# Four-network attention kernel on one core: attention in steps of two heads instead of one

## The chip, the core and the metric

The kernel runs on one core of a Trainium2 chip. The time is the device time of one execution, in microseconds (us). A core has five engines that run side by side and meet at semaphores: PE (TensorE, matrix products into PSUM), DVE (VectorE), ACT (ScalarE), POOL (GpSimd) and SP (SyncE, here the queue that starts most loads). In the profile PEld is PE's weight load, which overlaps its products. PSUM has eight banks. An engine takes its own instructions strictly in the order in which they are written.

## What is computed

Four layers in sequence on x of shape 8 x 112 x 512, with a context of 8 x 375 x 256. Layers 0, 1 and 3 are attention plus an MLP; layer 2 is a memory read with a gate. The attention part of layers 1 and 3, cut to what matters (mask is over the 375 keys, 16 heads of 64):

```python
q = layernorm(x) @ Wq * scale
k, v = split(media @ Wkv)
sim = einsum('bhid,bhjd->bhij', q, k)
sim = where(media_mask, sim, neg_inf)
out = einsum('bhij,bhjd->bhid', softmax(sim), v)
x = x + tanh(attn_gate) * (out @ Wo)
```

Layer 0 has a causal self-attention (112 x 112 per head, 16 heads of 32) and a cross-attention without a mask (112 x 375, 16 heads of 16). Layer 2 has one head without a mask.

## The kernel before

Everything stays in SBUF; weights come in blocks, are split by POOL into a high and a low part, and PE multiplies in three passes (high-high, high-low, low-high). Five attentions run one after the other between the dense stages: att_self (112 keys, causal), att_c0 (375 keys, no mask), att_1, att_2 (one head, no mask) and att_3 (375 keys, key mask). A **step** is one head of one batch element: 128 steps in four of them, 8 in att_2. Each engine has its own `attention(a)` loop over the steps, and only semaphores tie them together.

What happens to one head `s`:

- PE, `scores` (the products are L755, written for two heads at once, s and s+1, in even steps) into PSUM bank 3 + s % 2. So two banks hold one pair of scores, and the next pair waits for them.
- DVE, the minimum over the keys (scores are negated, so this is the softmax maximum). With a mask it is L1314, which adds the mask, writes `masked_t` in SBUF (two buffers) and gives the minimum; it signals `maxed`. Without a mask (att_c0, att_2) it is L1318, which only reduces.
- ACT, L988: exp with the row sum, from `masked_t`, or without a mask straight from the PSUM bank; it signals `exped`. Into one of `NPROB` = 3 buffers `probs_t`.
- DVE, one step later: reciprocal of the sum (L1321) and the scaling of the probabilities (L1325).
- PE, two steps later (`LAG` = 2), `turn`: three transposes (L766) into PSUM; ACT copies them to SBUF (L1006). One step later again, every fourth step, `weigh` (L809) multiplies four heads by the values.

PE's wait ahead of new scores says which of the two signals frees the bank:

```python
740:                     pe.wait_ge(a.maxed if a.mask else a.exped, s)
```

In att_1 and att_3 the keys and values of the coming heads are projected inside the same loop, one unit at a time. `projected(a, s)` says which units belong to step s: a K unit (keys of two heads, 6 products 128x376) in every even step, two pairs ahead of its use; V units (values of four heads) in two parts, part 0 with 12 products 128x256 and part 1 with 6. With `first` = -1 and `second` = 1, V units stand in odd steps. In att_c0 a K unit serves 8 heads and a V unit 16.

Each unit, and each tile of the dense stages, goes to one of three PSUM banks (`POOL` = 3), taken in turn. `begin_tile` makes PE wait until the tile three places earlier is emptied:

```python
529:                 if n >= POOL:
531:                     w, count = plan.order[n - POOL]
532:                     pe.wait_ge(emptied[w], count)
```

A V tile is emptied by ACT (the copy L979). A K tile is read first by ACT (high part, L972) and then by DVE, which subtracts the high part (L1281) and only then signals that the bank is empty. DVE does that one step after PE's, behind the scaling of that step. The order on every engine is the order in which these loops are written.

Of the kernel before, what the change touches and what calls it, by code (L numbers as in the profile page):

```python
# [29 lines left out]
F32 = mybir.dt.float32  # L30
# [3 lines left out]
ALU = mybir.AluOpType  # L34
# [23 lines left out]
NPROB = 3  # L58
# [112 lines left out]
class Attention:  # L171


    def __init__(self, name, nh, nk, group, outgroup, mask, k_heads, v_heads, sem):
# [6 lines left out]
        self.quad = min(4, nh)  # L181
        self.turn_w = max(group, self.chunks) * S
# [14 lines left out]
def build(nc, xT, ctxF, ctxK, kmask, tt, ttT, pos, walls, vecs, gates, consts, outT):  # L197
    ctx = ExitStack()
    with ctx:
# [89 lines left out]
        masked_t = sb("masked_t", [S, 2, S2])  # L289
# [6 lines left out]
        masked_s = [masked_t[:, i, :] for i in range(2)]  # L296
# [199 lines left out]
        def projected(a, s):  # L496
# [29 lines left out]
        def _(pe):  # L526
# [190 lines left out]
            def scores(a, s):  # L717
# [20 lines left out]
                if s >= 2:  # L738

                    pe.wait_ge(a.maxed if a.mask else a.exped, s)  # L740
# [91 lines left out]
            def attention(a):  # L832
                for s in range(a.steps + LAG + 2):
                    if s < a.steps:
                        if a is att_2 or s % 2 == 0:
                            scores(a, s)
                        for unit in projected(a, s):
                            project(a, *unit)
                        if a is att_self and s % 2 == 0 and s // NH + 1 < B:
                            values(s // NH + 1, s % NH // 8, s % 8 // 2)  # L840
# [58 lines left out]
        def _(act):  # L899
# [81 lines left out]
            def attention(a):  # L981
                for s in range(a.steps + LAG):
                    if s < a.steps:
                        act.wait_ge(a.maxed, s + 1)
                        if s >= NPROB:
                            act.wait_ge(a.turned, s - NPROB + 1)
                        src = masked_s[s % 2][:, 0:a.nk] if a.mask else s_bank(s)[:, 0:a.nk]
                        nc.scalar.activation(probs[s % NPROB][:, 0:a.nk], src, ACT.Exp, scale=-1.0,  # L988
                                             bias=nmin[:, s % NPROB:s % NPROB + 1],
                                             accum_out=rsum[:, s % NPROB:s % NPROB + 1]).then_inc(a.exped, 1)  # L990
                        for unit in projected(a, s):
                            project(a, *unit)
# [6 lines left out]
                    t = s - LAG  # L999
                    if t >= 0 and t % a.group == a.group - 1:  # L1000
# [133 lines left out]
        def _(dve):  # L1134
# [157 lines left out]

            def attention(a):
# [3 lines left out]
                wide = a.nk + a.nk % 2  # L1297
                for s in range(a.steps + LAG + 2):
                    r = s - 1
                    if s < a.steps:  # L1300
                        b, h = s // a.nh, s % a.nh
                        col = nmin[:, s % NPROB:s % NPROB + 1]
                        dve.wait_ge(a.scored, s + 1)
                        if a.mask:
                            if a.mask == "keys" and h == 0:

                                dve.wait_ge(a.mask_in[b % 2], 16 * (b // 2 + 1))
                                nc.vector.tensor_scalar(maskf[:, b % 2, :], mask8[:, b % 2, :], -BIG, BIG,
                                                        ALU.mult, ALU.add).then_inc(a.masked, 1)
                                dve.wait_ge(a.masked, b + 1)  # L1310
                            if s >= 2:
                                dve.wait_ge(a.exped, s - 1)
# [14 lines left out]
                    if a is att_self and 0 <= r < a.steps and r % 8 == 7 and r // NH + 1 < B:  # L1327
                        values(r // NH + 1, r % NH // 8)
# [432 lines left out]
```

## Time and profile before

| | us |
|---|---|
| median of 3 runs | 2151.87 (2148.35 to 2154.09) |
| the profiled execution, its own time | 2153.12 |
| its span, first to last instruction | 2151.3 |
| PE busy | 1999.6 (93%) |
| DVE busy | 1179.8 (55%) |
| ACT busy | 852.6 (40%) |
| POOL busy | 887.9 (41%) |

The profile follows one execution. Its page gives busy times, slices and the costliest groups; its views give busy times per stretch, the waits (who waited for whom), the chain of work that ended last, and a timeline of single instructions. A time such as 1060.95 is counted from the span's start. The granted clock of TensorE is 1.00 at 2.4 GHz and 0.50 at 1.2 GHz; a stretch between the two has seen both. The ends of matmuls are modelled, so two starts are the better measure of how fast PE goes on.

### The profile page before, as it was taken

The page shows a single profiled execution, that of the slowest core. Times are in us where ns is not written, and L with a number is a line of the kernel's source. Part 1 is how long each engine was busy: PE and PEld are TensorE (multiplying, and loading weights), DVE is VectorE, ACT ScalarE, POOL GpSimd, SP SyncE. Part 2 cuts the span into 40 slices and gives each one's busy share as a digit, 9 for nine tenths or more (in the row PEclk, how much of TensorE's full clock was granted, in tenths as well). Part 3 has the DMA queues.
Part 4 walks back from the last instruction along what each step waited for, and adds up shares of the span by engine and source line. Part 5 has one row for each costly group of instructions (what it writes and reads, how often), then busy time and mean ns, then how long its engine had stood idle before and what let it go on. Part 6 is the DMA issues. An engine that isn't in the chain of part 4 may idle for free.

```text
span 2151.3 us, 35629 instructions
## 1 busy us (share of the span) xinstructions
PE 1999.6 (93%) x12588; PEld 1694.3 (79%) x12588; DVE 1179.8 (55%) x3046; ACT 852.6 (40%) x2198; POOL 887.9 (41%) x1037
## 2 busy tenths in 40 slices
PE   4999897988889999999999999998878999998998
PEld 3865586766679999888888887996547888887898
DVE  6778766566555245354666645422165666664422
ACT  2026525565422112125666633322234666661321
POOL 3340302114048899974121126881043121103785
PEclk9999698897789999999999999999999999999999
DMA  3110100001013333331000022332131000001232
GB/s 120 40 55 2 45 8 15 9 21 50 3 43 105 117 108 114 122 103 36 14 20 12 12 83 69 108 108 75 67 102 42 9 18 12 22 2 40 88 109 83
DMA packets 38191, 118.87 MB, mean 55 GB/s; under 512 B 6169, under 2 KB 10265, under 8 KB 38017
## 3 DMA queue, kind: packets, MB, share of 16 engines
q1 hardware_dynamic: 31408, 107.92, 16.2%
q10 hardware_dynamic: 6608, 8.68, 1.4%
q8 instruction: 103, 1.69, 0.3%
q14 instruction: 72, 0.58, 0.1%
HBM read 114.75 MB, written 1.84 MB: 54 GB/s over the span
## 4 chain that ended last, share of the span: by engine, by line
PE 81%; DVE 9%; POOL 5%; issue 2%; ACT 2%; DMA 1%; DVEq 0%; SPq 0%; ACTq 0%; POOLq 0%
PE psum L544 15%; PE psum L545 13%; PE psum L546 13%; PE psum L755 8%; PE psum L766 7%; PE psum L809 6%; PE psum L537 4%; PE psum L660 4%; PE psum L662 4%; PE psum L661 4%; POOL wl L1603 3%; DVE rstd L1196 1%; DVE xc L1211 1%; POOL wh L1595 1%; PE psum L823 1%
## 5 line engine op out<-in xcount | busy, mean ns | idle before, releaser
L1603 POOL TENSOR_TENSOR wl<-raw,wh 128x256 fp32r<-128x256 f32 x656 | 517.7, 821 | 13.7
L1595 POOL TENSOR_SCALAR wh<-raw 128x1024 fp32r<-128x1024 f32 x164 | 183.7, 1120 | 459.5 <-PE psum L546 205.2
L544 PE MATMUL psum<-nh,wh 128*128 128x448 f32 x904 | 347.2, 384 | 14.5 <-DVEq L1379 7.8
L545 PE MATMUL psum<-nl,wh 128*128 128x448 f32 x904 | 336.9, 373 | 0.0
L546 PE MATMUL psum<-nh,wl 128*128 128x448 f32 x904 | 336.0, 372 | 0.0
L988 ACT ACTIVATE probs_t<-masked_t,nmin 112x375 f32<-112x375 f32 (+1 forms) x384 | 207.2, 540 | 129.8 <-DVE nmin L1314 113.3
L766 PE MATMUL psum<-cst,probs_t 112*125 112x112 f32 (+1 forms) x1304 | 240.5, 291 | 16.3 <-DVE probs_t L1325 16.2
L766 PEld LDWEIGHTS psum<-cst,probs_t 112*125 112x125 f32 (+1 forms) x1304 | 196.3, 194 | 59.0 <-DVE probs_t L1325 25.4
L1325 DVE TENSOR_SCALAR probs_t<-probs_t,rinv 112x376 f32<-112x376 f32 (+1 forms) x520 | 218.0, 419 | 18.5
L1451 DVE TENSOR_TENSOR hid_l<-scr,hid_h 128x448 fp32r<-128x448 f32 x108 | 94.1, 871 | 229.0 <-ACT hid_h L1063 228.4
L1314 DVE CUSTOM_DVE_ANT_0 masked_t<-psum,maskf 112x375 f32<-112x375 f32 x256 | 139.3, 545 | 124.4 <-PE psum L755 123.9
L544 PEld LDWEIGHTS psum<-nh,wh 128*128 128x128 f32 x904 | 174.9, 194 | 36.7 <-issue 12.5
L1006 ACT COPY probsT_t<-psum 125x336 f32<-125x336 f32 (+1 forms) x424 | 190.3, 449 | 26.9 <-PE psum L766 25.1
L545 PEld LDWEIGHTS psum<-nl,wh 128*128 128x128 f32 x904 | 174.6, 193 | 19.3 <-issue 4.9
L546 PEld LDWEIGHTS psum<-nh,wl 128*128 128x128 f32 x904 | 174.1, 193 | 14.7
L660 PE MATMUL psum<-hid_h,wh 128*128 128x448 f32 x432 | 157.9, 366 | 0.0
L662 PE MATMUL psum<-hid_h,wl 128*128 128x448 f32 x432 | 157.3, 364 | 0.0
L661 PE MATMUL psum<-hid_l,wh 128*128 128x448 f32 x432 | 157.2, 364 | 0.0
L1595 POOL TENSOR_SCALAR ctxh<-raw 128x750 fp32r<-128x750 f32 x24 | 19.8, 824 | 311.3 <-PE psum L546 189.7
L809 PE MATMUL psum<-probsT_t,v 125*64 125x112 f32 (+1 forms) x2304 | 141.9, 276 | 1.6 <-ACT probsT_t L1006 1.6
L1318 DVE TENSOR_REDUCE nmin<-psum 112x1 f32<-112x375 f32 x136 | 73.8, 544 | 106.1 <-PE psum L755 76.3
L809 PEld LDWEIGHTS psum<-probsT_t,v 125*64 125x64 f32 (+1 forms) x2304 | 118.5, 134 | 13.3 <-ACT probsT_t L1006 2.4
(178 smaller groups left out, 3854.8 us busy)
## 6 DMA issues: line engine op xcount, KB each, us to landing
raw<-in_walls SPq DMA_DIRECT2D x183, 512.0 KB, 3.5
raw<-in_ctxF SPq DMA_DIRECT2D x24, 375.0 KB, 3.0
ctxb<-in_ctxF ACTq DMA_DIRECT2D x8, 375.0 KB, 3.8
ctxt<-in_ctxK ACTq DMA_DIRECT2D x8, 375.0 KB
x<-in_xT ACTq DMA_DIRECT2D x2, 896.0 KB, 11.6
outT<-x SPq DMA_DIRECT2D x2, 896.0 KB, 5.8
mask<-in_kmask ACTq DMA_DIRECT2D x16, 41.0 KB, 2.6
vself<-in_tt SPq DMA_DIRECT2D x1, 448.0 KB, 6.8
```

The lines of the kernel that those rows point to most:

```text
L544: nc.tensor.matmul(out, ah, bh, start=(i == 0), stop=False)
L545: nc.tensor.matmul(out, ah, bl, start=False, stop=False)
L546: last = nc.tensor.matmul(out, al, bh, start=False, stop=(i == n - 1))
L660: nc.tensor.matmul(out, w[0][:, blk], ah, start=(i == 0), stop=False)
L661: nc.tensor.matmul(out, w[0][:, blk], al, start=False, stop=False)
L662: last = nc.tensor.matmul(out, w[1][:, blk], ah, start=False, stop=(i == nt - 1))
L766: last = nc.tensor.transpose(t_bank(g)[0:a.kw, o:o + S], probs[s % NPROB][:, c * a.kw:(c + 1) * a.kw], ident[0:S, 0:S])
L809: last = nc.tensor.matmul(pv_bank[o:o + w, col * S:(col + 1) * S], v1[0:KEYS, slot, c, ov:ov + w], pT, start=(c == 0), stop=(c == CH - 1))
L988: nc.scalar.activation(probs[s % NPROB][:, 0:a.nk], src, ACT.Exp, scale=-1.0, bias=nmin[:, s % NPROB:s % NPROB + 1], accum_out=rsum[:, s % ...
L1325: nc.vector.tensor_scalar(pr, pr, rinv[:, r % NPROB:r % NPROB + 1], None, ALU.mult)\
L1595: nc.gpsimd.tensor_scalar(high, src, 1.0, 1.0, ALU.mult, ALU.mult).then_inc(split_h, 1)
L1603: last = nc.gpsimd.tensor_tensor(low[cut], src[cut], high[cut].bitcast(F32), ALU.subtract)
```

## The change

The loops of all engines go by pairs of heads (`pair` = 2; 1 in att_2).

- DVE: first the two minima of pair n, then, for pair n-1, one reciprocal for both heads, two scalings, the subtractions of its K units, and the output.
- att_c0 takes the masked form of the minimum too, with a mask of zeros, so that its exp reads `masked_t` and PE's scores wait for `maxed` in all of them but att_2, whose own branch returns earlier.
- `masked_t` has four buffers (`NMASK`), laid over free space; `probs_t` has six.
- PE: scores of pair n, projections of both its heads, then `weigh` and after it both `turn`s, of pair n-2. `LAG` still is 2, now in pairs.
- ACT: both exps, then the copies of the projections, then the copies of the turned heads.
- V units of att_1 and att_3 move: `first` from -1 to 1, `second` from 1 to 2.

The diff, without unchanged surroundings:

```diff
-NPROB = 3
+NPROB = 6
+NMASK = 4
...
+        self.pair = min(2, nh)
...
-        masked_t = sb("masked_t", [S, 2, S2])
+        masked_t = at("masked_t", [S, NMASK, S2], F32, o_s + 2 * 4 * 8 * S)
...
-            first = {att_c0: -4}.get(a, -1)
-            second = {att_c0: -1}.get(a, 1)
+            first = {att_c0: -4}.get(a, 1)
+            second = {att_c0: -1}.get(a, 2)
             if s == -1:
-                return [("K", i, 0) for i in range(a.k_slots - 1)] + [("V", 0, 0)] + ([("V", 0, 1)] if second < 0 else [])
+                return [("K", i, 0) for i in range(a.k_slots - 1)] + ([("V", 0, 0), ("V", 0, 1)] if second < 0 else [])
...
-                    pe.wait_ge(a.maxed if a.mask else a.exped, s)
+                    pe.wait_ge(a.maxed, s)
...
# PE
-                for s in range(a.steps + LAG + 2):
-                    if s < a.steps:
-                        if a is att_2 or s % 2 == 0:
-                            scores(a, s)
-                        for unit in projected(a, s):
-                            project(a, *unit)
...
-                    if 0 <= s - LAG < a.steps:
-                        turn(a, s - LAG)
-                    w = s - LAG - 1
-                    if 0 <= w < a.steps and w % a.quad == a.quad - 1:
-                        weigh(a, w // a.quad)
+                pairs, wide = a.steps // a.pair, a.quad // a.pair
+                for n in range(pairs + LAG + 2):
+                    heads = range(a.pair * n, a.pair * n + a.pair)
+                    if n < pairs:
+                        scores(a, heads[0])
+                        for s in heads:
+                            for unit in projected(a, s):
+                                project(a, *unit)
...
+                    w = n - LAG - 1
+                    if 0 <= w < pairs and w % wide == wide - 1:
+                        weigh(a, w // wide)
+                    if 0 <= n - LAG < pairs:
+                        for s in heads:
+                            turn(a, s - LAG * a.pair)
...
# ACT
-                for s in range(a.steps + LAG):
-                    if s < a.steps:
+                pairs = a.steps // a.pair
+                for n in range(pairs + LAG):
+                    heads = range(a.pair * n, a.pair * n + a.pair)
+                    for s in heads if n < pairs else ():
                         act.wait_ge(a.maxed, s + 1)
                         if s >= NPROB:
                             act.wait_ge(a.turned, s - NPROB + 1)
-                        src = masked_s[s % 2][:, 0:a.nk] if a.mask else s_bank(s)[:, 0:a.nk]
+                        src = s_bank(s)[:, 0:a.nk] if a is att_2 else masked_s[s % NMASK][:, 0:a.nk]
...
+                    for s in heads if n < pairs else ():
                         for unit in projected(a, s):
                             project(a, *unit)
...
# DVE
+            def smallest(a, s):
...
+                dve.wait_ge(a.scored, s + 1)
+                if s >= NMASK:
+                    dve.wait_ge(a.exped, s - NMASK + 1)
...
+                m = {"causal": causal, "keys": maskf[:, b % 2, :], None: maskf[:, 0, :]}[a.mask]
+                nc.vector.tensor_tensor_reduce(out=masked_s[s % NMASK][:, 0:a.nk], in0=s_bank(s)[:, 0:a.nk],
...
+                for n in range(pairs + LAG + 3):
+                    if n < pairs:
+                        for s in range(a.pair * n, a.pair * n + a.pair):
+                            smallest(a, s)
+                    late = range(a.pair * (n - 1), a.pair * n) if 0 < n <= pairs else ()
+                    if late:
+                        own = slice(late[0] % NPROB, late[0] % NPROB + a.pair)
+                        dve.wait_ge(a.exped, late[-1] + 1)
+                        nc.vector.reciprocal(rinv[:, own], rsum[:, own]).then_inc(a.recip, 1)
+                        dve.wait_ge(a.recip, n)
+                    for r in late:
                         pr = probs[r % NPROB][:, 0:wide]
                         nc.vector.tensor_scalar(pr, pr, rinv[:, r % NPROB:r % NPROB + 1], None, ALU.mult)\
                             .then_inc(a.scaled, 1)
...
+                    for r in late:
...
                         for unit in projected(a, r):
                             project(a, *unit)
```

How the rows stand, at two places. Line numbers of the changed kernel are 3 higher on PE (L758 are the scores, L769 the transposes, L812 `weigh`) and differ on DVE (L1320 the minimum, L1340 the reciprocal, L1344 the scaling, L1291 the subtraction for a K bank).

PE in att_1, one pair in the middle of the stage, before (ctxh,kvwh 128x376 opens a K unit, kvwh,ctxh 125x256 opens a V unit, `emptied_act` and `emptied_dve` are the waits of `begin_tile`):

```order
L755 MATMUL psum<-kk,qd 112x376 [waits cross1_maxed,emptied_dve]
L755 MATMUL psum<-kk,qd 112x376 x3
L755 MATMUL psum<-kk,ql 112x376 x2
L544 MATMUL psum<-ctxh,kvwh 128x376 [waits emptied_act,split_l]
...
L766 MATMUL psum<-cst,probs_t 125x112 [waits cross1_probs_out,cross1_scaled]
L766 MATMUL psum<-cst,probs_t 125x112 x2
L809 MATMUL psum<-probsT_t,v_73 64x112 [waits cross1_out,emptied_act,cross1_probs_out]
L809 MATMUL psum<-probsT_t,v_73 64x112 x11
L544 MATMUL psum<-kvwh,ctxh 125x256 [waits emptied_dve,split_l]
```

The same place now:

```order
L758 MATMUL psum<-kk,qd 112x376 [waits cross1_maxed,emptied_dve,split_l]
L758 MATMUL psum<-kk,qd 112x376 x3
L758 MATMUL psum<-kk,ql 112x376 x2
L547 MATMUL psum<-ctxh,kvwh 128x376 [waits emptied_act,split_l]
...
L547 MATMUL psum<-kvwh,ctxh 125x256 [waits emptied_dve,split_l]
...
L812 MATMUL psum<-probsT_t,v_73 64x112 [waits cross1_out,emptied_act,cross1_probs_out]
L812 MATMUL psum<-probsT_t,v_73 64x112 x11
L769 MATMUL psum<-cst,probs_t 125x112 [waits cross1_probs_out,cross1_scaled]
L769 MATMUL psum<-cst,probs_t 125x112 x2
```

The V unit moved up: it stood behind three transposes (and, in every second pair, `weigh`), and stands right behind the K unit of the same pair. The tile three places ahead of it is a K tile in both: before, that of the pair before, with a step and more in between; now that of the pair before too, with only this pair's scores and K unit in between.

DVE in att_1, before, from one subtraction for a K bank (L1281) to the next (`out_group` is left out):

```order
L1281 TENSOR_TENSOR kk<-psum,kk 128x376 [waits cross1_k_high,tile_ready]
...
L1314 ISA masked_t,nmin<-psum,maskf 112x375 [waits cross1_exped,cross1_scored]
L1314 ISA nmin 112x1
L1321 RECIPROCAL rinv<-rsum 112x1 [waits cross1_exped]
L1325 TENSOR_SCALAR probs_t<-probs_t,rinv 112x376 [waits cross1_recip]
L1314 ISA masked_t,nmin<-psum,maskf 112x375 [waits cross1_exped,cross1_scored]
L1314 ISA nmin 112x1
L1321 RECIPROCAL rinv<-rsum 112x1 [waits cross1_exped]
L1325 TENSOR_SCALAR probs_t<-probs_t,rinv 112x376 [waits cross1_recip]
L1281 TENSOR_TENSOR kk_92<-psum,kk_92 128x376 [waits cross1_k_high,tile_ready]
```

The same stretch now:

```order
L1291 TENSOR_TENSOR kk_92<-psum,kk_92 128x376 [waits cross1_k_high,tile_ready]
...
L1320 ISA masked_t,nmin<-psum,maskf 112x375 [waits cross1_exped,cross1_scored]
L1320 ISA nmin 112x1
L1320 ISA masked_t,nmin<-psum,maskf 112x375 [waits cross1_exped,cross1_scored]
L1320 ISA nmin 112x1
L1340 RECIPROCAL rinv<-rsum 112x2 [waits cross1_exped]
L1344 TENSOR_SCALAR probs_t<-probs_t,rinv 112x376 [waits cross1_recip]
L1344 TENSOR_SCALAR probs_t<-probs_t,rinv 112x376
L1291 TENSOR_TENSOR kk<-psum,kk 128x376 [waits cross1_k_high,tile_ready]
```

One reciprocal is gone, and both minima stand ahead of what belongs to the pair before. The subtraction before was that of a K unit of the step just past, behind one minimum of the same pair; now it is that of the pair before, behind both minima of the next pair.

## Rows read from the trace of the kernel before

**Rows 1.** The page, busy time, share of the span and instructions of PE.

```profile
PE 1999.6 (93%) x12588; PEld 1694.3 (79%) x12588; DVE 1179.8 (55%) x3046; ACT 852.6 (40%) x2198; POOL 887.9 (41%) x1037
```

**Rows 2.** Busy time by stretch: att_self, att_c0, att_1, att_2, att_3.

```profile
core 0: us, PE busy (x) PEld busy (x) DVE busy (x) ACT busy (x) POOL busy (x), PEclk, DMA share, GB/s
137.00:262.00 125.00, 116.25 (x801) 69.61 (x799) 105.03 (x582) 76.86 (x295) 21.92 (x29) 0.87 0.10 29
...
340.00:587.00 247.00, 215.70 (x1740) 171.14 (x1740) 154.05 (x455) 140.34 (x408) 51.56 (x61) 0.82 0.07 21
992.00:1258.00 266.00, 265.99 (x2367) 236.28 (x2366) 180.35 (x621) 172.25 (x492) 43.67 (x49) 1.00 0.06 14
1487.00:1541.00 54.00, 40.17 (x185) 26.65 (x186) 11.04 (x32) 14.69 (x35) 0.00 (x0) 0.97 0.27 84
1660.00:1932.00 272.00, 272.00 (x2426) 241.17 (x2424) 184.05 (x637) 176.65 (x505) 43.71 (x49) 1.00 0.05 14
```

**Rows 3.** Waits of PE in att_c0 (338 to 587): who for whom, us, times, longest.

```profile
PE psum L755 <- ACT probs_t L988: 23.6, 34, 1.7
PE psum L766 <- DVE probs_t L1325: 8.5, 11, 2.5
```

**Rows 4.** Chain that ended last: start us, us, what; weigh in att_c0 and att_1.

```profile
445.63 1.27 PE psum L809 x24
452.66 1.27 PE psum L809 x24
...
1045.75 1.30 PE psum L809 x24
1054.51 1.30 PE psum L809 x24
```

**Rows 5.** Timeline in att_1: start us, us, engine line op out<-in xcount [idle before].

```profile
1058.47 0.36 DVE L1308 TENSOR_SCALAR maskf<-mask 112x375 f32<-112x375 uint8 x1 [1.80 <-PE psum L755]
...
1060.52 0.42 DVE L1325 TENSOR_SCALAR probs_t<-probs_t,rinv 112x376 f32<-112x376 f32 x1
...
1060.85 0.54 DVE L1281 TENSOR_TENSOR kk<-psum,kk 128x376 fp32r<-128x376 f32 x1
...
1060.95 0.59 PE L755 MATMUL psum<-kk,qd 64*112 64x376 f32 x4
...
1061.76 0.55 DVE L1314 CUSTOM_DVE_ANT_0 masked_t<-psum,maskf 112x375 f32<-112x375 f32 x1 [0.37 <-PE psum L755]
...
1062.23 0.16 DVE L1321 RECIPROCAL rinv<-rsum 112x1 f32<-112x1 f32 x1
...
1062.35 0.61 ACT L988 ACTIVATE probs_t<-masked_t,nmin 112x375 f32<-112x375 f32 x1 [0.30 <-DVE nmin L1314]
1062.42 0.42 DVE L1325 TENSOR_SCALAR probs_t<-probs_t,rinv 112x376 f32<-112x376 f32 x1
...
1062.78 0.48 PE L766 MATMUL psum<-cst,probs_t 112*125 112x112 f32 x3
```

**Rows 6.** Timeline in att_c0.

```profile
458.55 0.76 PE L755 MATMUL psum<-kk,qmx 32*112 32x376 f32 x6 [0.82 <-ACT probs_t L988]
...
459.35 0.55 DVE L1318 TENSOR_REDUCE nmin<-psum 112x1 f32<-112x375 f32 x1 [0.62 <-PE psum L755]
...
459.93 0.57 ACT L988 ACTIVATE probs_t<-psum,nmin 112x375 f32<-112x375 f32 x1 [1.10 <-DVE nmin L1318]
...
460.50 0.43 ACT L1006 COPY probsT_t<-psum 125x336 f32<-125x336 f32 x1
...
460.91 0.57 ACT L988 ACTIVATE probs_t<-psum,nmin 112x375 f32<-112x375 f32 x1
```

**Rows 7.** Chain that ended last, att_1: three transposes.

```profile
1057.42 0.32 PE psum L766 x3
```

**Rows 8.** Timeline of PE in att_c0 while the granted clock was low.

```profile
346.59 1.28 PE L755 MATMUL psum<-kk,qmx 32*112 32x376 f32 x6 [0.18 <-ACT probs_t L988]
...
348.70 2.46 PE L809 MATMUL psum<-probsT_t,v 125*32 125x112 f32 x24
```

More of the change, by code:

```diff
@@ L288, in build @@
         o_a = place[0]
-        masked_t = sb("masked_t", [S, 2, S2])
+        masked_t = at("masked_t", [S, NMASK, S2], F32, o_s + 2 * 4 * 8 * S)
+        assert 2 * 4 * 8 * S + 4 * NMASK * S2 <= o_n - o_s
         probs_t = sb("probs_t", [S, NPROB, 376])
@@ L295, in build @@
         vS = vself[0:S, :].rearrange("p (b d) -> p b d", b=B)
-        masked_s = [masked_t[:, i, :] for i in range(2)]
+        masked_s = [masked_t[:, i, :] for i in range(NMASK)]
         probs = [probs_t[:, i, :] for i in range(NPROB)]
@@ L998, in attention @@
                             context(a, s + 2)
-                    t = s - LAG
-                    if t >= 0 and t % a.group == a.group - 1:
+                    for t in range(heads[0] - LAG * a.pair, heads[0] - LAG * a.pair + a.pair):
+                        if t < 0 or t % a.group < a.group - 1:
+                            continue
                         g = t // a.group
@@ L1291, in values @@
                                                ALU.mult, ALU.add).then_inc(emptied["dve"], 1)
+            def smallest(a, s):
+                b, h = s // a.nh, s % a.nh
+                col = nmin[:, s % NPROB:s % NPROB + 1]
+                dve.wait_ge(a.scored, s + 1)
+                if s >= NMASK:
+                    dve.wait_ge(a.exped, s - NMASK + 1)
+                if a is att_2:
+                    nc.vector.tensor_reduce(col, s_bank(s)[:, 0:a.nk], AX_X, ALU.min).then_inc(a.maxed, 1)
+                    return
+                if a.mask == "keys" and h == 0:
+                    dve.wait_ge(a.mask_in[b % 2], 16 * (b // 2 + 1))
+                    nc.vector.tensor_scalar(maskf[:, b % 2, :], mask8[:, b % 2, :], -BIG, BIG,
+                                            ALU.mult, ALU.add).then_inc(a.masked, 1)
+                    dve.wait_ge(a.masked, b + 1)
+                m = {"causal": causal, "keys": maskf[:, b % 2, :], None: maskf[:, 0, :]}[a.mask]
+                nc.vector.tensor_tensor_reduce(out=masked_s[s % NMASK][:, 0:a.nk], in0=s_bank(s)[:, 0:a.nk],
+                                               in1=m, scale=1.0, scalar=BIG, op0=ALU.add, op1=ALU.min,
+                                               accum_out=col).then_inc(a.maxed, 1)
             def attention(a):
@@ L1296, in attention @@
                     dve.wait_ge(chain, link(nc.vector.memset(probs_t[:, :, S2:S2 + 1], 0.0)))
[L1297 to L1312, printed above, removed]
-                            m = causal if a.mask == "causal" else maskf[:, b % 2, :]
-                            nc.vector.tensor_tensor_reduce(out=masked_s[s % 2][:, 0:a.nk], in0=s_bank(s)[:, 0:a.nk],
-                                                           in1=m, scale=1.0, scalar=BIG, op0=ALU.add, op1=ALU.min,
-                                                           accum_out=col).then_inc(a.maxed, 1)
-                        else:
-                            nc.vector.tensor_reduce(col, s_bank(s)[:, 0:a.nk], AX_X, ALU.min).then_inc(a.maxed, 1)
-                    if 0 <= r < a.steps:
-                        dve.wait_ge(a.exped, r + 1)
-                        nc.vector.reciprocal(rinv[:, r % NPROB:r % NPROB + 1], rsum[:, r % NPROB:r % NPROB + 1])\
-                            .then_inc(a.recip, 1)
-                        dve.wait_ge(a.recip, r + 1)
@@ new lines, in attention @@
+                if a is att_c0:
+                    dve.wait_ge(chain, link(nc.vector.memset(maskf[:, 0, :], 0.0)))
+                pairs, wide = a.steps // a.pair, a.nk + a.nk % 2
+                for n in range(pairs + LAG + 3):
[9 more added lines that the diff above has]
+                    for r in late:
```

15 lines of the change are left out of this document (7 added, 8 removed).

## The prediction

> **What bounds the kernel now.** I read the page first: PE is busy for 93% of the span [rows 1]. A mean says little, so next came the busy times of the attention stretches, with the granted clock [rows 2]. The reader should see two kinds of stage. In att_1 and att_3 PE has no idle time at all (265.99 of 266 us, 272.00 of 272) at a clock of 1.00, while DVE is busy for 68% and ACT for 65%: PE sets the time there. In att_c0 PE is busy for 215.7 of 247 us, and at a clock of 0.82, that is, about 0.36 of the time at 1.2 GHz and the rest at 2.4 GHz. The waits say what PE lacks there: 23.6 us for ACT's exp, which frees the score banks, and 8.5 us for the scaled probabilities [rows 3]. att_self (0.87) is nearly full, and att_2 is short. Together att_c0 has some 32 us of waits and a slow clock to give; att_1 and att_3, 538 us long, have nothing to give and can only lose.
>
> **The change in att_c0.** Four heads (a quad) take 7.03 us where the clock is high: from one `weigh` to the next, 445.63 to 452.66 [rows 4]. PE's new scores wait for the second exp of the pair. With `maxed` they wait for the second minimum only, and the two minima stand first. What limits next? DVE per quad now: four minima at 0.55, four scalings at 0.42, two reciprocals at 0.16, 4.2 us. ACT: four exps and four copies at about 0.61 and 0.43, 4.2 us. PE's own work is somewhat below 4.5. All three could do more than one quad in 5 us, so the latency of the longest loop decides. It runs from the scores of an odd pair over the exps and, behind them on ACT, the two copies of turned heads, to `weigh` in the next pair, then the two turns, then the scores of the pair after. From [rows 6]: scores to the first minimum 0.80 (458.55 to 459.35); minimum to exp 0.58; two exps at 0.61 each, 1.22 (0.57 from PSUM, start to next start, and 0.04 more from SBUF, since the exp from `masked_t` takes 0.61 in [rows 5] and that from PSUM 0.57); two copies 0.43 and 0.43; 0.05 to PE; `weigh` 1.30 [rows 4]; six transposes 0.64, twice the 0.32 of [rows 7]. Sum 5.45, so I take 5.5 us per quad. K and V units mostly fit into PE's wait in that loop. 32 quads give 176 us; the copy of a V unit that stands between exps and transposed copies on ACT, once per batch element and by the nearest copy's 0.43, adds 8 x 0.43 = 3; start and drain I estimate at 10. Then the clock. At 1.2 GHz the scores take 1.28 instead of 0.76 and `weigh` 2.46 instead of 1.30 [rows 8], which makes the loop about 7.7. If the slow share stayed 0.36 the stage would lose another 20 us, if it vanished none; PE is busier per microsecond than before, so I take the value between, 14. Sum 203, against 247: **-44 us**, between -20 and -65 (the bounds are the loop at 6.0 with the slow share unchanged, and at 5.2 with none).
>
> **att_self, att_2.** In att_self DVE is busy 105 of 125 us. 64 of 128 reciprocals at 0.16 go, 10 us of DVE, but PE was busy for 116 of these 125 us and the last batch, which has no value products to fill PE, stays thin. **-3 us** (-12 to +3). att_2 keeps its steps of one head; only `weigh` and `turn` change places. 0. Five drains that are one pair longer: **+2**. The masked minimum in att_c0 takes as long as the reduction that it replaces (0.55 and 0.55 [rows 5, 6]): 0.
>
> **att_1 and att_3, the wait that is new.** Per quad PE needs 8.76 us here, 1045.75 to 1054.51 [rows 4], with no wait. The products are the same ones, and as many entries into and exits from the tiled products; I cost the new order of PE's own work at 0. But the V unit now stands right behind the K unit of its pair, and its bank is the one that held the K tile of the pair before. That bank is free when DVE has subtracted (the order rows on both engines). DVE does so behind both minima of *this* pair, one reciprocal and two scalings, and the minima need this pair's scores. So in each pair:
>
> - PE from the scores' start to the point where it wants the bank: 1060.95 to 1062.78 [rows 5], 1.83 us (six score products and the K unit).
> - DVE from the same start: first minimum at +0.81 (1061.76); the second 0.47 to 0.55 later, I take 0.51; the reciprocal 0.47 after that one (1061.76 to 1062.23); scaling 0.19 later (1062.42); the second scaling 0.33 later, the subtraction 0.33 later (1060.52 to 1060.85 shows scaling to subtraction); the subtraction itself 0.54; 0.05 to PE. Sum 3.23.
>
> PE waits 3.23 - 1.83 = **1.40 us in each pair**. Queued behind it on PE are `weigh`, both turns and the next scores, and for those scores DVE and ACT wait in turn, so nothing makes it up. Ends of the unseen spacings: with all the shortest 3.14, wait 1.31; with each operation at its full length (0.55, 0.55, 0.16, 0.42, 0.42, 0.54) and 0.3 for restart and release, 3.55 to 3.6, wait 1.75. The middle value is nearest, since the rows show DVE starting the next operation before the last one's end. Pairs 1 to 61 of each stage have both a V unit and a K tile before it: 122 x 1.40 = **+171 us** (160 to 214). The key mask of each batch element (0.36, with its release 0.39 [rows 5]) now stands in that chain too: 16 x 0.39 = **+6 us**. Before, all of this lay beside a full PE. Deeper probability and mask buffers remove no wait here, since PE had none.
>
> Sum: 2153.1 (the profiled execution, 1.3 above the median) - 44 - 3 + 2 + 171 + 6 = **2285 us**.
>
> **Rivals.**
>
> - *The subtraction is in time* (the case on the other side). Mechanism: the bank in front of each V unit of att_1 and att_3 is free when PE comes, because PE is further behind than I think. Then these stages stay at 266 and 272 us, and the time is 2153 - 44 - 3 + 2 = 2108, faster. It decides at the point where the wait per pair is 45 / 122 = 0.37 us: below that the change gains. For it: DVE has a third of its time free in these stages [rows 2]. Against: it is not a matter of load, since the minima cannot begin before the scores of the same pair, and three operations more follow. 0.09.
> - *att_1 and att_3 lose the clock as well.* PE would wait for 1.4 of every 5.8 us. In att_c0 it idled for 31 of 247 us and ran at 0.82; in att_2 it idled for 14 of 54 and kept 0.97 [rows 2]. The products that surround the new wait are full-width as in att_2, not the narrow ones of att_c0, so I hold the clock. If a share of 0.36 were slow as in att_c0, a quad at 1.2 GHz would take about 17 us (PE's pieces 1.7 to 1.9 times as long [rows 6, 8], and the wait shrinks to 0.2), one at 2.4 GHz 11.6, the mean 13.1, which is 1.5 x 64 = 98 us more: 2383. 0.09.
> - *att_c0 gives nothing*: the loop over ACT turns out as long as the 7.03 us that it replaces, for instance since ACT's copies wait for transposes in turn. Then 2285 + 44 = 2329. For it: three engines come close to one another. 0.12.
> - The forecast: 0.70.
>
> By the Trainium skill (TensorE: Matmul & The Clock Gate, "What's actually happening") the slow clock is the default and activity lifts it. By that rule a stage whose PE waits a quarter of its time could lose the clock, which is the second rival with its 2383; the att_2 row, with as large a share of waiting at 0.97, speaks against it, and the att_c0 row at 0.82 shows that it happens in this kernel.
>
> **How the numbers follow.** The likeliest case alone runs from 2153 + 160 + 6 - 65 - 12 = 2242 to 2153 + 214 + 6 - 20 + 5 = 2358. The third rival lies inside. I add a little below and part of the clock rival above: 2235 to 2375, which leaves out the faster case and half of the clock case, and some error of mine. Faster by over 0.3%, about what a measurement of this kernel can tell from none: 0.08; within 0.3%: 0.02; slower: 0.90.
>
> **What would show it.** After the change, PE's waits in att_1 and att_3 have a new first line: V products (psum<-kvwh,ctxh) waiting for DVE's subtraction, about 61 times in each stage, 1.4 us each. The stages grow to some 355 us each, with PE busy for about three quarters, and `weigh` follows `weigh` at 11.6 us. In att_c0 the wait for the exp is gone, the remaining wait is that of `weigh` for ACT's copies or of scores for the minimum, and the stage is near 203 us with a clock over 0.85. The forecast is wrong if the V products start without a wait, if the stretch of att_c0 does not shrink, or if the clock of att_1 leaves 1.00.

## The result, and the profile after

The changed kernel takes 2358.99 us (2355.06 to 2363.9, 4 runs) beside 2150.11 us for the kernel before. The ratio is 1.097, with a 95% interval of 1.0938 to 1.1002: 9.7% slower. The profiled execution has a span of 2360.6 us, 209.3 more than before. The forecast was 2285 us, in a range of 2235 to 2375.

The page after. PE's busy time has hardly moved (2036.5 beside 1999.6 us), its share has fallen. One group of PE, which had no idle time before it and was not even among the groups shown, now has most of PE's idle time:

```profile
PE 2036.5 (86%) x12588; PEld 1694.4 (72%) x12588; DVE 1155.1 (49%) x2919; ACT 848.3 (36%) x2198; POOL 886.1 (38%) x1037
...
L547 PE MATMUL psum<-kvwh,ctxh 128*125 128x256 f32 x384 | 124.0, 323 | 190.5 <-DVE kk L1291 190.5
```

The waits of PE over the whole span (who for whom: us in total, times, longest) give its name. L547 with kvwh,ctxh is the first product of a V unit, L1291 is DVE's subtraction for a K bank:

```profile
PE psum L547 <- DVE kk L1291: 190.5, 122, 3.2
```

122 times, 61 in each of att_1 and att_3. That is the count of the forecast, to the pair. The waits are not all alike: 91 of them last about 1.3 us, 18 last 1.7 to 1.9, 12 last 3.2, and one 1.1. The busy times by stretch (columns as in [rows 2]; the rows answer to those of att_c0, att_1, att_2 and att_3 there) show where the time came from:

```profile
324.00:535.00 211.00, 190.73 (x1739) 152.08 (x1740) 150.20 (x526) 140.49 (x415) 53.53 (x62) 0.92 0.08 24
940.00:1336.00 396.00, 298.24 (x2437) 248.42 (x2437) 184.94 (x577) 181.01 (x508) 47.40 (x56) 0.97 0.04 11
1567.00:1614.00 47.00, 32.14 (x153) 23.94 (x154) 11.05 (x32) 10.49 (x26) 0.00 (x0) 0.84 0.32 96
1745.00:2141.00 396.00, 299.41 (x2446) 249.34 (x2446) 184.05 (x578) 181.22 (x508) 44.15 (x51) 0.97 0.04 11
```

For a finer ledger I take the first and the last score product of each attention from the timelines, and the stretches between them:

| stretch, us | before | after | difference |
|---|---|---|---|
| att_self, first to last scores | 121.4 | 109.0 | -12.4 |
| att_c0, first to last scores | 241.7 | 200.5 | -41.2 |
| att_1 | 272.0 | 390.5 | +118.5 |
| att_2, first scores to the next stage | 38.6 | 46.2 | +7.6 |
| att_3 | 272.0 | 391.4 | +119.4 |
| all else | 1205.6 | 1223.0 | +17.4 |
| span | 2151.3 | 2360.6 | +209.3 |

Some 10 us of the difference in "all else" lie between the last scores of att_1 and the transposes of att_2, where more of the time ran at 1.2 GHz: from 1331 to 1372, directly behind att_1, the granted clock was 0.83; in the same place before, 1262 to 1295, it was 1.00.

One pair in att_1, from the timeline after (start us, us, engine line op, operands, count, idle before). It answers to [rows 5]:

```profile
1068.43 0.60 PE L758 MATMUL psum<-kk,qd 64*112 64x376 f32 x4
...
1069.12 0.44 PE L547 MATMUL psum<-ctxh,kvwh 128*128 128x376 f32 x1
1069.23 0.55 DVE L1320 CUSTOM_DVE_ANT_0 masked_t<-psum,maskf 112x375 f32<-112x375 f32 x1 [4.66 <-PE psum L758]
...
1069.70 0.54 DVE L1320 CUSTOM_DVE_ANT_0 masked_t<-psum,maskf 112x375 f32<-112x375 f32 x1
...
1070.17 0.16 DVE L1340 RECIPROCAL rinv<-rsum 112x2 f32<-112x2 f32 x1
...
1070.37 0.74 DVE L1344 TENSOR_SCALAR probs_t<-probs_t,rinv 112x376 f32<-112x376 f32 x2
...
1071.02 0.54 DVE L1291 TENSOR_TENSOR kk<-psum,kk 128x376 fp32r<-128x376 f32 x1
...
1071.71 0.35 PE L547 MATMUL psum<-kvwh,ctxh 128*125 128x256 f32 x1 [1.28 <-DVE kk L1291]
```

Read it from the top. The scores start at 1068.43, the first minimum 0.80 later, the second 0.47 after the first, the reciprocal 0.47 after that, the scalings at +1.94, the subtraction (of the K tile of the pair before) at +2.59, and the V product at +3.28, which is 0.15 behind the end of the subtraction. DVE had been idle for 4.66 us ahead of the first minimum. It is not short of time at all; it cannot begin earlier.

The distances from one pair's scores to the next in att_1 repeat with a period of one batch element: 10.42, 4.80, 7.01, 5.40, 7.01, 4.81, 6.99, 4.79 us. Two pairs took 8.76 before and take 11.80 now. Two things stand out: the 10.42 where 7.0 is usual, at each new batch element, and the 5.40 where 4.8 is usual. The 10.42 occurs at six of the seven new batch elements in each of the two stages; the last one takes 7.41.

### The profile page after: what moved, and what is told of

Same layout as the page of the kernel before. It is cut to its first block, busy times and chain, and to the rows that moved or that the text cites. A ratio compares the mean times of both kernels' runs of the same rounds, so it can differ in the third digit from the quotient of the medians.

```text
span 2360.6 us, 35595 instructions
## 1 busy us (share of the span) xinstructions
PE 2036.5 (86%) x12588; PEld 1694.4 (72%) x12588; DVE 1155.1 (49%) x2919; ACT 848.3 (36%) x2198; POOL 886.1 (38%) x1037
## 4 chain that ended last, share of the span: by engine, by line
PE 71%; DVE 15%; issue 8%; POOL 3%; ACT 1%; DMA 1%; DVEq 0%; SPq 0%; ACTq 0%; POOLq 0%
PE psum L547 12%; PE psum L548 11%; PE psum L549 11%; PE psum L758 7%; PE psum L769 6%; PE psum L812 6%; PE psum L540 4%; PE psum L663 3%; PE psum L665 3%; PE psum L664 3%; DVE probs_t L1344 3%; DVE masked_t L1320 3%; DVE kk L1291 2%; POOL wl L1621 2%; DVE xc L1221 1%
## 5 line engine op out<-in xcount | busy, mean ns | idle before, releaser
L1320 DVE CUSTOM_DVE_ANT_0 masked_t<-psum,maskf 112x375 f32<-112x375 f32 x384 | 195.1, 546 | 438.5 <-PE psum L758 437.9
L547 PE MATMUL psum<-nh,wh 128*128 128x448 f32 x904 | 351.8, 389 | 14.4 <-DVEq L1397 7.8
L996 ACT ACTIVATE probs_t<-masked_t,nmin 112x375 f32<-112x375 f32 (+1 forms) x512 | 279.0, 546 | 203.3 <-DVE nmin L1320 203.3
L547 PE MATMUL psum<-kvwh,ctxh 128*125 128x256 f32 x384 | 124.0, 323 | 190.5 <-DVE kk L1291 190.5
L547 PEld LDWEIGHTS psum<-kvwh,ctxh 128*125 128x125 f32 x384 | 77.1, 201 | 226.0 <-issue 184.3
L1344 DVE TENSOR_SCALAR probs_t<-probs_t,rinv 112x376 f32<-112x376 f32 (+1 forms) x520 | 215.1, 455 | 9.4
L769 PE MATMUL psum<-cst,probs_t 112*125 112x112 f32 (+1 forms) x1304 | 205.5, 290 | 0.4 <-ACT probsT_t L1016 0.3
L547 PEld LDWEIGHTS psum<-nh,wh 128*128 128x128 f32 x904 | 177.3, 196 | 37.5 <-issue 12.5
L548 PEld LDWEIGHTS psum<-nl,wh 128*128 128x128 f32 x904 | 177.2, 196 | 20.5 <-issue 5.3
L769 PEld LDWEIGHTS psum<-cst,probs_t 112*125 112x125 f32 (+1 forms) x1304 | 166.6, 191 | 35.1 <-issue 15.1
L1016 ACT COPY probsT_t<-psum 125x336 f32<-125x336 f32 (+1 forms) x424 | 170.7, 449 | 47.6 <-PE psum L769 47.0
L985 ACT COPY v<-psum 125x512 f32<-125x512 f32 (+1 forms) x144 | 68.7, 477 | 313.5 <-PE psum L812 222.6
```

The lines of the kernel that those rows point to most:

```text
L547: nc.tensor.matmul(out, ah, bh, start=(i == 0), stop=False)
L548: nc.tensor.matmul(out, ah, bl, start=False, stop=False)
L769: last = nc.tensor.transpose(t_bank(g)[0:a.kw, o:o + S], probs[s % NPROB][:, c * a.kw:(c + 1) * a.kw], ident[0:S, 0:S])
L1320: nc.vector.tensor_tensor_reduce(out=masked_s[s % NMASK][:, 0:a.nk], in0=s_bank(s)[:, 0:a.nk], in1=m, scale=1.0, scalar=BIG, op0=ALU.add, ...
L1344: nc.vector.tensor_scalar(pr, pr, rinv[:, r % NPROB:r % NPROB + 1], None, ALU.mult)\
```

## Experiments

All are made from the changed kernel, but for e7_before_c0_copy. Each gives its time, and where it matters the stages, measured as in the table above on the one profiled execution. A ratio is to the kernel before, which ran again beside it; its time then stands behind "beside". Where the text says "in one run" there is no interval.

### The subtraction in its own pair

```diff
-                        for unit in projected(a, r):
+                        for unit in projected(a, r) if a.mask != "keys" else ():
                             project(a, *unit)
+                    for s in range(a.pair * n, a.pair * n + a.pair) if a.mask == "keys" and n < pairs else ():
+                        for unit in projected(a, s):
+                            project(a, *unit)
```

> The changed kernel, but in att_1 and att_3 DVE subtracts for a K bank in the pair in which PE fills it, behind the scalings and ahead of the next pair's minima. Theory (PE's V products wait for the bank of the K tile of the pair before): the 122 waits of 190.5 us in all go, att_1 and att_3 return from 390 to about 270 us each, and with them the slow starts of batch elements; what the change wins in att_self and att_c0 stays. 2359 - 2 x 119 = about 2120 us, below the kernel before at 2150. Rival (the length comes from V units that stand one pair later, or from the pairwise order of PE itself): the stages stay near 390 us and the time near 2359. Rival (DVE now waits for ACT's cast and delays the minima): the waits move to the scores, 2200 to 2300.

Measured: 2121.77 us (2108.95 to 2135.06), beside 2154.66; ratio 0.9852, interval 0.9796 to 0.9908. att_1 and att_3 take 272.1 us each, as before the change, and the pairs alternate between 5.48 and 3.28 us with no slow start of a batch element. The wait of V products for L1291 is gone from PE's list. From its timeline, the same place in a pair:

```profile
1056.70 0.45 ACT L978 CAST kk<-psum 128x376 fp32r<-128x376 f32 x1
...
1057.25 0.55 DVE L1291 TENSOR_TENSOR kk<-psum,kk 128x376 fp32r<-128x376 f32 x1 [0.47 <-ACT kk L978]
...
1057.38 0.60 PE L758 MATMUL psum<-kk,qd 64*112 64x376 f32 x4
...
1058.44 0.54 DVE L1320 CUSTOM_DVE_ANT_0 masked_t<-psum,maskf 112x375 f32<-112x375 f32 x1
```

DVE does now wait for ACT's cast, for 0.47 us, and its next minimum comes 1.06 us behind the scores' start instead of 0.80. Neither costs anything: nothing on PE needs that minimum before the next pair's scores. So the whole loss of 119 us in each of these stages was the place of one DVE instruction in each pair. The rival that holds the later V units or PE's order for the cause falls, since both are unchanged here. The other rival, that the waits move to the scores, did not happen either.

The four times of this kernel spread over 26 us; 2108.95 goes with a mean granted clock of 0.971, 2135.06 with 0.954. Only the execution of 2119.55 us was traced, so in which stages the others differ from it is not shown.

### The subtraction ahead of the scalings

```diff
+                    for r in late if a.mask == "keys" else ():
+                        for unit in projected(a, r):
+                            project(a, *unit)
                     if late:
                         own = slice(late[0] % NPROB, late[0] % NPROB + a.pair)
```

(and the same loop below left to the other attentions)

> The changed kernel, but in att_1 and att_3 the subtraction for the K bank of the pair before stands ahead of the reciprocal and the two scalings, still behind both minima. Theory: the chain from the scores to the free bank loses the reciprocal and the scalings, 3.29 - 0.85 = 2.44 us, PE's wait falls from 1.3 to about 0.45 us per pair (122 pairs: -104 us), and at the start of a batch element, where the two scalings took 1.71, by 1.9 us: about 2359 - 104 - 15 = 2240 us. Rival (the wait is not made of this chain): 2359.

Measured: 2209.74 us in one run; att_1 and att_3 at 319.0 us. PE's waits:

```profile
PE psum L547 <- DVE kk L1291: 65.7, 122, 1.4
```

Still 122 times, but 65.7 instead of 190.5 us, 1.02 us less in each pair. The usual pairs fell by 0.85 (7.0 to 6.15, 4.80 to 3.95), which is the reciprocal and the two scalings (0.19 and twice 0.33 in the sum of the forecast). The start of a batch element fell by 3.3, from 10.42 to 7.08. The time fell by more than was expected (149 us, not 119). Most of the surplus is in the two odd places of a batch element. The starts gave twice what was put down for them, since the slow scalings left the chain and no stretch at the lower clock follows the wait any more, which is 1.4 us at the longest; the granted clock is 1.00 in both stages. The pairs of 5.40 fell to 3.95 too. So the two parts of the chain moved here, the reciprocal and the scalings, count in the wait with the sizes of the forecast. The other parts were not moved one by one.

### The V unit behind the turns

```diff
                         for s in heads:
                             for unit in projected(a, s):
-                                project(a, *unit)
+                                if a.mask != "keys" or unit[0] == "K":
+                                    project(a, *unit)
...
+                    for s in heads if a.mask == "keys" and n < pairs else ():
+                        for unit in projected(a, s):
+                            if unit[0] == "V":
+                                project(a, *unit)
```

> The changed kernel, but in att_1 and att_3 PE does the V unit of a pair behind its turns (and, in even pairs, behind weigh and turns). DVE is as it was. Theory: the chain to the free bank stays 3.29 us, but PE has 0.85 us more to do meanwhile in odd pairs and 2.1 us more in even ones, so the wait is about 0.5 us in odd pairs and none in even ones: 31 x 2 x 0.5 = 31 us of 190 left, 2359 - 160 - 30 for the batch starts = 2170 to 2200 us. Rival (V units late in themselves): no change or slower.

Measured: 2185.43 us in one run; att_1 and att_3 at 307.4 us. The pairs are 5.49 and 4.15: even pairs, which have `weigh` and two turns to do meanwhile, are back at their old length, and odd ones are 0.87 us above their 3.28. PE's waits:

```profile
PE psum L547 <- DVE kk L1296: 52.2, 64, 1.3
```

64 waits instead of 122, as expected for the odd pairs; 0.8 us each in the mean, longer than the 0.5 us that I had put down. DVE's order is untouched here. The same chain is harmless where PE has other work, and costs what sticks out beyond it.

### Without POOL's split of the contexts

```diff
-                nc.gpsimd.tensor_scalar(high, src, 1.0, 1.0, ALU.mult, ALU.mult).then_inc(split_h, 1)
+                cut = (slice(None), slice(None), slice(0, 2)) if u[1] in ("ctx1", "ctx3") and u[2] >= 2 else (slice(None),)
+                nc.gpsimd.tensor_scalar(high[cut], src[cut], 1.0, 1.0, ALU.mult, ALU.mult).then_inc(split_h, 1)
...
-                    pieces = [(slice(None), k) for k in range(KC)]
+                    pieces = [(slice(None), 0, slice(0, 2))] if u[1][3:] in "13" and u[2] >= 2 else [(slice(None), k) for k in range(KC)]
```

This kernel leaves most of the context split out: from the third batch element on, POOL splits two columns only. The contexts are still loaded whole.

> The changed kernel, but POOL splits only the first two columns of each context from the third batch element on in att_1 and att_3 (that part of the computation is left out). Theory: at each batch start DVE's mask conversion (0.89 for 0.36) and its scalings (1.71 for 0.74) are slow because POOL works at the same time, and the 3.2 us wait of PE is followed by 3.4 us at the lower clock. With POOL's context split gone the pair at a batch start falls from 10.4 us to about 8 (6 batch starts in each of two stages, 12 x 2.4 = 29 us less, 2330). The query split stays and may hold part of it. Rival (the slow start has to do with the mask's load or its wait alone): the pair stays at 10.4 us and the time at 2359.

Measured: 2324.09 us in one run, 35 less than the changed kernel. The pair at the start of a batch element takes 7.40 us instead of 10.42 in 11 of the 12 places, and the usual ones stay (7.0, 4.8). What happens there is seen in the changed kernel's timeline, at 1085:

```profile
1085.54 1.91 POOL L1621 TENSOR_TENSOR ctxl<-raw,ctxh 128x375 fp32r<-128x375 f32 x2
...
1085.85 0.89 DVE L1316 TENSOR_SCALAR maskf<-mask 112x375 f32<-112x375 uint8 x1 [1.75 <-PE psum L758]
...
1087.92 1.71 DVE L1344 TENSOR_SCALAR probs_t<-probs_t,rinv 112x376 f32<-112x376 f32 x2
...
1088.28 1.13 POOL L1586 TENSOR_TENSOR ql<-q,qd 128x448 fp32r<-128x448 f32 x1
...
1090.23 0.51 PE L547 MATMUL psum<-kvwh,ctxh 128*125 128x256 f32 x1 [3.18 <-DVE kk L1291]
```

The mask conversion takes 0.89 us instead of the 0.36 of [rows 5] while POOL splits the context, and the two scalings take 1.71 instead of 0.74 while POOL splits the queries, which it comes to only behind the context. PE then waits 3.18 us, and after that its first V product takes 0.51 instead of 0.35: the granted clock was at 0.5 for 3.4 us there, and at six such places in each of the two stages (att_3 has a seventh, behind a wait of 1.88 us). From the first V product to `weigh` PE needs 2.79 us instead of 1.57, and `weigh` takes 1.61 instead of 1.30, start to next start. So of the 3.42 us above a usual pair 1.90 are a longer wait and 1.53 the lower clock.

Of the 10.42 us, 3.0 hang on POOL's context split and what follows from it. The remaining 7.40 are the usual pair plus the 0.39 of the mask conversion, the price of the forecast. The query split that comes alone in the middle of a batch element gives the 5.40: there the scalings take 1.34 instead of 0.74 (0.60 us, and the pair is 0.59 longer). The contexts are still loaded here, so the 3.0 us are not the price of the loads.

The total is less clean than the pair. Twelve starts at 3.0 us would be 36, about what the time fell by, but that is chance: att_1 and att_3 together are only 27 us shorter. Some single pairs became longer (up to 7.5 where 7.0 is usual, and one in each stage up to 8.9), since nine stretches at the lower clock remain in the two stages, now behind waits of 1.7 to 2.2 us. The rest of the difference lies outside these stages, and no experiment ties it to the split.

### att_2 with its turn first

e1_own_pair, and for att_2 PE's turn ahead of `weigh`:

```diff
+                    if a is att_2 and 0 <= n - LAG < pairs:
+                        turn(a, n - LAG)
                     if 0 <= w < pairs and w % wide == wide - 1:
                         weigh(a, w // wide)
-                    if 0 <= n - LAG < pairs:
+                    if a is not att_2 and 0 <= n - LAG < pairs:
```

> e1_own_pair, and in att_2 PE does its turn ahead of weigh again, as in the kernel before. Theory: the 7.6 us that att_2 grew (38.6 to 46.2 from its first product to the end) come from the turn that stands behind weigh, which waits for the output bank; att_2 returns to about 39 us, the time to about 2113 us, still faster than before with its whole interval below 1. Rival (att_2 grew through loads or the clock alone): 46 us and 2121.

Measured: 2106.72 us (2105.56 to 2108.04) beside 2153.2; ratio 0.9777, interval 0.9745 to 0.9809. att_2 takes 39.4 us, where e1_own_pair has 46.3. This version is 2.2% faster than the kernel before, and takes 10.7% less than the changed kernel (2106.72 / 2358.99 = 0.893), from which it differs by two places in the order.

### What shortens att_c0

e6_c0_from_psum keeps the pairs and takes the masked copy away in att_c0; e7_before_c0_copy is the kernel before with the copy alone.

```diff
# e6_c0_from_psum, from e1_own_pair
-                    pe.wait_ge(a.maxed, s)
+                    pe.wait_ge(a.maxed if a.mask else a.exped, s)
...
-                        src = s_bank(s)[:, 0:a.nk] if a is att_2 else masked_s[s % NMASK][:, 0:a.nk]
+                        src = s_bank(s)[:, 0:a.nk] if not a.mask else masked_s[s % NMASK][:, 0:a.nk]
...
-                if a is att_2:
+                if not a.mask:
                     nc.vector.tensor_reduce(col, s_bank(s)[:, 0:a.nk], AX_X, ALU.min).then_inc(a.maxed, 1)
...
# e7_before_c0_copy, from the kernel before (the zeros of the mask and its index are left out here)
-                    pe.wait_ge(a.maxed if a.mask else a.exped, s)
+                    pe.wait_ge(a.maxed, s)
...
-                        src = masked_s[s % 2][:, 0:a.nk] if a.mask else s_bank(s)[:, 0:a.nk]
+                        src = s_bank(s)[:, 0:a.nk] if a is att_2 else masked_s[s % 2][:, 0:a.nk]
...
-                        if a.mask:
+                        if a is not att_2:
```

> e1_own_pair, but in att_c0 the minimum only reduces, exp reads the score bank and the next scores wait for exp again; the order by pairs stays. If the masked copy is what shortens att_c0 (241.7 to about 205 us from the first scores to the last), this stage returns to 235 to 245 us. If the order by pairs does it, it stays near 205. I expect most with the copy: the loop would be scores 0.80, two minima 1.0, the exps' end 0.8 and the release, 2.8 us plus PE's remaining work, so 225 to 240 us and 2145.

> The kernel before, with the masked copy in att_c0 alone: DVE writes masked_t there too, exp reads it, scores wait for the minimum. Everything else goes head by head as before. If the copy is what counts, att_c0 falls from 241.7 to 205 to 215 us and the time to about 2120, with att_1 and att_3 at 272. If both parts are needed, att_c0 lies between 215 and 240, the time between 2130 and 2150.

Measured:

| | att_c0, us | of it at 1.2 GHz, us | time, us |
|---|---|---|---|
| before | 241.7 | 79.5 | 2153 |
| pairs without the copy (e6) | 230.9 | 68.3 | 2147.22, one run |
| the copy without pairs (e7) | 216.7 | 61.4 | 2122.61 (2119.47 to 2126.07) |
| both, changed kernel | 200.5 | 27.3 | 2358.99 |
| both, e1_own_pair | 207.6 | 37.5 | 2121.77 |
| both, e5_own_pair_att2 | 200.5 | 27.3 | 2106.72 |

The copy alone gives 25 us, the pairs alone 11, both together 34 to 41. Each of these comes from one trace, and kernels with the same order in att_c0 differ by up to 7 us there, so the 11 us are the least certain. In each of them less of the stage ran at 1.2 GHz, too. e7_before_c0_copy is 0.9853 of the kernel before (0.9822 to 0.9884) with a handful of changed lines. PE's waits in att_c0 (320 to 580) show why each alone is not enough. Of e6_c0_from_psum:

```profile
PE psum L758 <- ACT probs_t L996: 31.4, 34, 2.2
```

and of e7_before_c0_copy:

```profile
PE psum L766 <- DVE probs_t L1327: 13.6, 12, 2.9
```

Without the copy the score bank waits for the exp as before ([rows 3]). Without the pairs, DVE's scaled probabilities come late for a `turn` two heads behind. That the stage differs between kernels of the same order, 200.5 and 207.6 us, goes with the time at the lower clock, 27.3 and 37.5 us.

### Four probability buffers instead of six

e1_own_pair with one number changed:

```diff
-NPROB = 6
+NPROB = 4
```

> e1_own_pair with four probability buffers instead of six. Exp of pair n then waits for the turns of pair n-2, which PE does in the same pair. If the depth counts, att_c0 grows, by up to 1 us in each of 64 pairs (205 to 230 or more, the time to 2145), and att_1 and att_3 stay at 272 since PE sets them. If it does not, all stages stay within 2 us of e1_own_pair.

Measured: 2242.71 us in one run. att_c0 grew to 251.2 us, more than I had put down, and att_1 and att_3 grew too, to 304.2 us each, where I had expected 272. The waits of PE (first line) and of ACT (second):

```profile
PE psum L547 <- DVE kk L1291: 35.5, 118, 0.6
```

```profile
ACT probs_t L996 <- PE psum L769: 425.6, 241, 5.2
```

With four buffers exp of pair n waits for the turns of pair n-2, which PE does behind its projections in the same pair. ACT's cast of the K tile stands behind those exps, DVE's subtraction behind the cast, and so PE's V unit of the next pair finds the same bank not yet free, 118 times. I had looked at who waits for the exp and not at what is queued behind it. The timeline shows one such chain: exp starts at 1073.75, 3.40 us late for the transposes, the cast at 1074.95, the subtraction at 1075.50, having waited 2.36 us for the cast, and PE's V product at 1076.19. So the six buffers are a condition of the order by pairs, worth 120 us against four, measured in one run.

### Not tried

To move the V units back alone (`first` and `second` as before) looks impossible in this order; this is read from the loops, and no run shows it. ACT's copy of a V unit waits for the `weigh` two units earlier; with the unit in the pair before, that `weigh` stands on PE behind work that waits for ACT's later copies, and both would wait forever. The later places of the V units belong to the pairs, and e1_own_pair shows that they cost nothing.

## Why the prediction was right, point by point

- **What bounds the kernel.** Right: att_1 and att_3 had nothing to give. With the new wait gone, e1_own_pair is back at 272.1 us in both and not below.
- **The new wait.** Right in mechanism and count (122). Per usual pair the chain is 3.28 us for the 3.23 of the forecast: the second minimum came 0.04 sooner, and the release to PE took 0.15 instead of 0.05. Two pairs have grown by 3.04 us where 2.80 were forecast. Over 61 pairs that is 93 us for each stage, 186 for both, for 171. The profile's own wait, 1.28 to 1.30, is shorter than the 1.52 by which a pair grew, since it is counted from the modelled end of the last product before it. The forecast's upper end of this chain was added up wrongly: its full lengths and the 0.3 make 3.75 us and not 3.55 to 3.6, which would be a wait of 1.92. Nothing hangs on it, since the measured chain lies near the middle value.
- **The start of a batch element.** The mechanism was right, the size was not. Forecast: 16 x 0.39 = 6 us. Measured: 12 starts with 3.4 us each (41 us), 16 pairs with 0.6 us (9 us), for the rest 1. This is the term that makes most of the 74 us between 2285 and 2359: 51 us for 6. The step that failed is "The key mask of each batch element (0.36 ...) now stands in that chain too": it took DVE's durations from pairs in which POOL rests. PE's last products with the old context and the old queries release POOL's splits of the new ones (the context split at 1084.64 had waited 25.86 us for PE), and these now fall upon the lengthened chain. Of the 3.4 us at each start some 1.5 are the lower clock behind the longer wait. Nothing in the sum asked what else starts at the moment when a batch element changes.
- **The clock.** The forecast held it at 1.00 in att_1 and named any departure from that as a sign of being wrong; it was 0.97. So this step was wrong in part. The usual wait of 1.3 us left the clock alone, over hundreds of microseconds, but each of the twelve waits of 3.2 us goes with 3.4 us at the lower level. Between the two it is not settled: of the 18 waits of 1.7 to 1.9 us one was followed by such a stretch, and of 31 waits of 1.7 to 2.2 us in e4_small_ctx_splits nine were. The second rival's price, a share of 0.36 at the lower clock, did not come: in att_1 20.5 of 390.5 us were. The row that the forecast leaned on, att_2 at 0.97, was weaker than it looked: the same stage ran at 0.84 in the changed kernel, with PE busy for 32.14 of 47 us.
- **att_c0.** Forecast -44, measured -41.2, by two errors that cancel; that the number is so close is luck. The loop by pairs is longer than 5.5 us: two pairs take 5.5 to 6.4 us at the upper clock, 6.1 in the mean. And less of the stage ran at 1.2 GHz (27.3 us of 200.5, a share of 0.14, half of what the middle value stood for). The rival "att_c0 gives nothing" fell.
- **att_self.** Forecast -3, measured -12.4. A value step of DVE ahead of a minimum held PE up in one of eight pairs, which took 2.06 us instead of 1.45. It is now hidden: in the steady part all pairs are 1.45 or 1.92. That is some 4 us. Less time was spent at the lower clock too (13.4 us for 29.9), most of it at the two ends of the stage; why is not shown. I had costed the reciprocals and not the freed place in the order.
- **att_2 and the drains.** Forecast +2, measured +7.6 and some 17. "Only `weigh` and `turn` change places. 0" is the failed step: e5_own_pair_att2 took the 7 us back with that order alone. The stretch behind att_1 came with a slower clock, which was not in the sum. Its cause stays open: with att_1 back at 272 us, the time from its last scores to the first transposes of att_2 was 235.0 us in e1_own_pair and 241.0 in e6_c0_from_psum, where the changed kernel has 243.7 and the kernel before 232.9.
- **The rival on the other side.** "The subtraction is in time" did not happen in the changed kernel, but e1_own_pair makes it so. It put the time at 2108; measured were 2121.77, and 2106.72 with att_2 in order.

## What to carry over

When a loop is regrouped, look for every instruction that frees a buffer and ask what now stands ahead of it on its engine, and whether that in turn needs the very engine which waits for the buffer. Here a 0.54 us subtraction behind two minima of the next pair closed such a ring, and no amount of free time on DVE helped. Take the durations of a chain that becomes exposed from the moment at which it will run, with the other engines' bursts in it, not from the quietest place of the trace.

## What the runs showed of the hardware

- DVE's scaling from SBUF to SBUF (112x376) and the conversion of the mask take longer while POOL is at work: 1.71 us for two scalings instead of 0.74, 0.89 instead of 0.36 for the mask. The minima, which read PSUM, kept their 0.55 in the same pair. With POOL's context split left out, e4_small_ctx_splits shortened that pair by 3.0 us.
- TensorE's clock: waits of 1.3 us in every pair of 5 to 7 us left the granted clock at 1.00, and each wait of 3.2 us went with 3.4 us at 0.5, in which a V product took 0.41 instead of 0.28. Waits of 1.7 to 2.2 us were followed by such a stretch in 1 case of 18 in the changed kernel and in 9 of 31 in e4_small_ctx_splits.
